# Inputs of phase two loaded during the last unit of phase one, and two waits moved

## The diff under test

In the last unit of phase one SyncE also issues seven loads: y, z and x of chunks 0 and 1 at steps 20 to 37, and the output projection's weights at step 48. They go into buffers of phase one that the last unit no longer uses (half of `xc`, `win`, `tap_diag`, `xb`), and phase two keeps y, z, xr and w_out in those. Its rows of z are therefore 515 elements apart. The identity matrix is kept, too, and not made again. SyncE no longer waits for the stores of y and z at the end of the first block; it does so in phase two, ahead of the load of chunk 2. ScalarE takes silu of chunks 0 and 1 one behind the other, and VectorE gates chunk 1 ahead of the router's weights of chunk 0.

```diff
+CHUNK_LOAD_AT = (20, 23, 26, 29, 34, 37)
+W_OUT_AT = 48
...
+        ident = kept("ident", [P, P])
+        tap_diag = kept("tap_diag", [P, CT, TAPS, P])
+        xb = kept("xb", [P, TT, DM])
+        io = kept("io", [P, CT, T])
+        win = kept("win", [P, 2, CT, T + HALO])
+        xc = kept("xc", [P, 2, CT, TC])
+        ys = kept("ys", [P, TC])
+        y2 = xc[:, 0, :, :].rearrange("p (s h) (w e) -> p s (h w) e", s=2, w=2)
+        z2 = win[:, :, :, 0:T]
+        xr2 = tap_diag[:, :, :, :].rearrange("p (s a) (b k) n -> p s (a b) (k n)", s=2, b=2)
+        w_out2 = xb[:, :, :]
+        in_loaded = [sem(f"in2_loaded{k}") for k in (0, 1)]
+        w_out_loaded = sem("w_out_loaded")
+        y_stored = sem("y_stored")
+        z_stored = [sem(f"z_stored{m}") for m in range(CT)]
...
+                def load_chunk(part):
+
+                    c, what = divmod(part, 3)
+                    if part == 0:
+                        for m in range(CT):
+                            sp.wait_ge(z_stored[m], 16 * (NCH - 2))
+                        sp.wait_ge(skip_added, CT * (NU - 1))
+                        sp.wait_ge(dx_ready, CT * (NU - 1))
+                        freed(sp, ("conv", NU - 1, 2 * CT - 2))
+                        freed(sp, ("conv", NU - 1, 2 * CT - 1))
+                    if what == 0:
+                        sp.dma_start(y2[:, c, :, :], y_dram[c].rearrange("p (t e) -> p t e", e=DI)).then_inc(in_loaded[c], 16)
+                    if what == 1:
+                        sp.dma_start(z2[:, c, :, :], z_dram[c].rearrange("p (m t) -> p m t", t=T)).then_inc(in_loaded[c], 16)
+                    if what == 2:
+                        sp.dma_start(xr2[:, c, :, :], x_chunk[c, :, :, :]).then_inc(in_loaded[c], 16)
+
+                def load_w_out():
+
+                    full(sp, ("turn", front_of(NU - 1), 1))
+                    sp.dma_start(w_out2, out_w.rearrange("(k p) e -> p k e", p=P)).then_inc(w_out_loaded, 16)
...
+                    if v is None and j in CHUNK_LOAD_AT:
+                        load_chunk(CHUNK_LOAD_AT.index(j))
+                    if v is None and j == W_OUT_AT:
+                        load_w_out()

                 store_y(GROUPS - 1)
-                sp.wait_ge(y_stored, 32 * GROUPS)
-                for m in range(CT):
-                    sp.wait_ge(z_stored[m], 16 * NCH)
...
-        ident = sb("ident2", [P, P])
-        w_out = sb("w_out", [P, CT, DM])
...
-        y = sb("y", [P, 2, TT, DI])
-        z = sb("z", [P, 2, CT, T])
         yg = sb("yg", [P, CT, T])
-        xr = sb("xr", [P, 2, TT, DM])
...
             def load(c, slot):
                 for dst, src in ((y, y_dram), (z, z_dram)):
-                    sp.dma_start(dst[:, slot, :, :].rearrange("p t n -> p (t n)"), src[c, :, :]).then_inc(in_loaded[slot], 16)
+                    sp.dma_start(dst[:, slot, :, :], src[c, :, :].rearrange("p (t n) -> p t n", n=T)).then_inc(in_loaded[slot], 16)
                 sp.dma_start(xr[:, slot, :, :], x_chunk[c, :, :, :]).then_inc(in_loaded[slot], 16)
 
-            load(0, 0)
-            sp.dma_start(w_out[:, :, :], out_w.rearrange("(k p) e -> p k e", p=P)).then_inc(w_loaded, 16)
             sp.dma_start(w_gate[:, :, :], gate_w.rearrange("(k p) e -> p k e", p=P)).then_inc(w_loaded, 16)
             sp.dma_start(b_gate[:, :], gate_b.partition_broadcast(P)).then_inc(w_loaded, 16)
             sp.dma_start(b_exp[:, :], expert_b).then_inc(w_loaded, 16)
-            load(1, 1)
             for e in range(NE):
                 sp.dma_start(w_exp[:, :, e * DM:(e + 1) * DM], expert_w[e].rearrange("(k p) e -> p k e", p=P)).then_inc(e_loaded, 16)
+            sp.wait_ge(y_stored, 2 * 16 * CT * NCH)
+            for m in range(CT):
+                sp.wait_ge(z_stored[m], 16 * NCH)
             sp.wait_ge(v_ready, 2)
             load(2, 0)
...
-            nc.gpsimd.memset(ident[:, :], 0.0).then_inc(made, 1)
             nc.gpsimd.memset(half_power[:, :], -0.5)
             for e in range(NR):
-                nc.gpsimd.memset(first_key[:, :, e], 16.0 - e)
-            pool.wait_ge(made, 1)
-            nc.gpsimd.affine_select(out=ident[:, :], in_=ident[:, :], compare_op=ALU.not_equal, fill=1.0,
-                                    base=0, pattern=[[-1, P]], channel_multiplier=1).then_inc(made, 1)
+                last = nc.gpsimd.memset(first_key[:, :, e], 16.0 - e)
+            last.then_inc(made, 1)
...
-            pe.wait_ge(made, 2)
             turn(0, 0)
-            pe.wait_ge(w_loaded, 16 * 4)
+            pe.wait_ge(w_out_loaded, 16)
             project(0)
             transpose(0, 0)
+            pe.wait_ge(w_loaded, 16 * 3)
             router(0, 0)
             turn(1, 1)
...
                     silu(c + 2, slot)
+                    nc.scalar.preload_act_table_set(EXP_AND_LOG)
 
             def silu(c, slot):
 
                 act.wait_ge(in_loaded[slot], loads_of(c, slot))
                 nc.scalar.activation(z[:, slot, :, :], z[:, slot, :, :], ACT.Silu).then_inc(z_ready, 1)
-                nc.scalar.preload_act_table_set(EXP_AND_LOG)
 
             silu(0, 0)
+            silu(1, 1)
+            nc.scalar.preload_act_table_set(EXP_AND_LOG)
             head(0, 0)
-            silu(1, 1)
             run(act, body)
...
-            dve.wait_ge(made, 2)
             gate(0, 0)
             residual(0, 0)
             moments(0, 0, 0)
             norm(0, 0, 0, v)
-            dve.wait_ge(w_loaded, 16 * 4)
+            dve.wait_ge(w_loaded, 16 * 3)
             logits(0)
+            gate(1, 1)
+            dve.wait_ge(made, 1)
             for stage in range(4):
                 weights(0, 0, stage)
-            gate(1, 1)
             run(dve, body)
```

More of the change, by code:

```diff
@@ L182, in sem, with kept @@
             return ctx.enter_context(nc.semaphore(name))
+        def kept(name, shape):
+            return ctx.enter_context(nc.sbuf_tensor(name, shape, fp32))
+        ident = kept("ident", [P, P])
[13 more added lines that the diff above has]
+        z_stored = [sem(f"z_stored{m}") for m in range(CT)]
         with ExitStack() as one:
@@ L189, in pb @@
                 return one.enter_context(nc.psum_tensor(name, shape, fp32))
-            ident = sb("ident", [P, P])
             w_in = sb("w_in", [P, KC, 2 * DI])
@@ L195, in mamba_moe @@
             taps = sb("taps", [P, 2, CT, TAPS])
-            tap_diag = sb("tap_diag", [P, CT, TAPS, P])
             skip = sb("skip", [P, 2, CT])
@@ L207, in mamba_moe @@
             series_b = sb("series_b", [P, 1])
-            xb = sb("xb", [P, TT, DM])
             sq = sb("sq", [P, 2, TT])
@@ L212, in mamba_moe @@
             xnT = sb("xnT", [P, KC, T])
-            io = sb("io", [P, CT, T])
-            win = sb("win", [P, 2, CT, T + HALO])
-            xc = sb("xc", [P, 2, CT, TC])
             rows = sb("rows", [64, TC])
@@ L225, in mamba_moe @@
             carry = sb("carry", [P, CT, NS])
-            ys = sb("ys", [P, TC])
             y_fwd = sb("y_fwd", [P, TC])
@@ L258, in mamba_moe @@
             xi_stored = [sem(f"xi_stored{m}") for m in range(CT)]
-            z_stored = [sem(f"z_stored{m}") for m in range(CT)]
             win_loaded = [sem(f"win_loaded{k}") for k in (0, 1)]
@@ L290, in mamba_moe @@
             y_taken = sem("y_taken")
-            y_stored = sem("y_stored")
             fwd_loaded = sem("fwd_loaded")
@@ L1273, in _, with experts @@
                 steps(unit)
-        experts(nc, sem, x_chunk, out_chunk, y_dram, z_dram, out_w, gate_w, gate_b, expert_w, expert_b)
-def experts(nc, sem, x_chunk, out_chunk, y_dram, z_dram, out_w, gate_w, gate_b, expert_w, expert_b):
+        experts(nc, sem, x_chunk, out_chunk, y_dram, z_dram, ident, y2, z2, xr2, w_out2, in_loaded, w_out_loaded, y_stored, z_stored,
+                 gate_w, gate_b, expert_w, expert_b)
+def experts(nc, sem, x_chunk, out_chunk, y_dram, z_dram, ident, y, z, xr, w_out, in_loaded, w_out_loaded, y_stored, z_stored,
+            gate_w, gate_b, expert_w, expert_b):
     fp32 = mybir.dt.float32
@@ L1339, in experts @@
         made = sem("made2")
-        in_loaded = [sem(f"in2_loaded{k}") for k in (0, 1)]
         e_loaded = sem("e2_loaded")
```

## What the kernel has to compute

```python
def mamba_dir(xi, z, ...):            # once forward, once on the reversed sequence
    xc = silu(causal_dwconv(xi))
    dt, Bm, Cm = split(xc @ xproj_w.T)
    delta = softplus(dt @ dtproj_w.T + dtproj_b)
    h = exp(delta * A) * h + (delta * xc) * Bm      # scan over time, 16 states a channel
    return ((h * Cm).sum(-1) + D * xc) * silu(z)
xi, z = split(rmsnorm(x) @ in_proj_w.T)             # x is (4, 2048, 256), xi and z have 512 channels
y = 0.5 * y_forward + 0.5 * y_backward
x = layernorm(x + y @ out_proj_w.T + x)
p = softmax(x @ gate_w.T + gate_b)                  # 8 experts and 2 null ones, best 2 taken, renormed
x = layernorm(x + sum_e combine[e] * (x @ expert_w[e] + expert_b[e]))
```

## Where the time went without the edit

| what | value |
| --- | --- |
| time, median of 3 | 4033.94 us (4033.59 to 4055.47) |
| the profiled execution, its own time | 4033.18 us |
| its span in the profile | 4031.4 us |
| busy share, whole span | TensorE 88%, VectorE 89%, ScalarE 74%, GpSimd 78% |
| mean DMA rate, whole span | 196 GB/s |
| last y store issued, first phase | 3283.00 us |
| first matmul of the experts | about 3325 us |

### Profiler output for the unedited kernel

One profiled execution on the slowest core, in us unless ns is written; L12 is line 12 of the kernel. 1 busy time (PEld: TensorE's weight loads), 2 busy tenths in 40 slices (PEclk: granted clock), 3 DMA queues, 4 the chain that ended last, 5 costly groups with the idle time before them and its releaser, 6 DMA issues. The chain is left out here.

```text
span 4031.4 us, 57038 instructions
## 1 busy us (share of the span) xinstructions
PE 3536.9 (88%) x18464; PEld 2393.0 (59%) x18464; DVE 3581.8 (89%) x3197; ACT 2977.0 (74%) x5864; POOL 3160.5 (78%) x1469
## 2 busy tenths in 40 slices
PE   7888898988888988988898989888888769999998
PEld 3666666656566666656566666666666555555554
DVE  3999999999999999999999999999999966767666
ACT  5989899989898999898989998988898841111110
POOL 2999999999999999999999999999999950000000
PEclk9999999999999999999999999999999879999999
DMA  4666677666666776666667767666666561211110
GB/s 148 222 226 216 232 240 240 229 227 231 221 219 226 241 238 232 224 236 224 224 222 244 241 228 236 226 217 223 223 220 218 207 225 63 89 63 63 65 66 16
DMA packets 342916, 791.36 MB, mean 196 GB/s; under 512 B 31928, under 2 KB 159424, under 8 KB 337376
## 3 DMA queue, kind: packets, MB, share of 16 engines
q1 hardware_dynamic: 342624, 787.84, 57.8%
HBM read 708.05 MB, written 79.69 MB: 195 GB/s over the span
## 5 line engine op out<-in xcount | busy, mean ns | idle before, releaser
L1228 POOL TENSOR_TENSOR c_sb<-state,c_sb 128x1024 f32<-128x1024 f32 x1024 | 2398.0, 2371 | 66.6 <-DVE state L1121 64.8
L668 PEld LDWEIGHTS y_ps<-ident,c_sb 128*128 128x128 f32 x8192 | 977.8, 146 | 416.4 <-issue 249.2
L668 PE MATMUL y_ps<-ident,c_sb 128*128 128x128 f32 x8192 | 1112.1, 282 | 60.7 <-POOL c_sb L1228 56.7
L941 ACT ACTIVATE decay<-delta,neg_a 128x1024 f32<-128x1024 f32 x912 | 1036.2, 1140 | 160.0 <-DVE state L1121 147.6
L1121 DVE TENSOR_TENSOR_SCAN state<-decay,carry,u_ps 128x1024 f32<-128x1024 f32 x456 | 1058.0, 2339 | 18.9 <-PE u_ps L656 7.9
L1121 DVE TENSOR_TENSOR_SCAN state<-decay,u_ps 128x1024 f32<-128x1024 f32 x456 | 1031.6, 2280 | 20.5 <-PE u_ps L656 9.5
L931 ACT ACTIVATE dxs<-dxT,bT 128x128 f32<-128x128 f32 x2688 | 819.4, 391 | 3.4 <-issue 0.4
L1099 DVE TENSOR_TENSOR u_ps<-dx,u_ps 128x1024 f32<-128x1024 f32 x576 | 697.8, 1211 | 58.9 <-PE u_ps L628 52.4
L656 PE MATMUL u_ps<-ident,dxs 128*128 128x128 f32 x2688 | 395.3, 295 | 208.4 <-DVE state L1121 137.4
L1420 POOL TENSOR_SCALAR rs<-mv 128x4 f32<-128x4 f32 x32 | 7.3, 230 | 695.4 <-DVE mv L1594 695.4
L568 PE MATMUL work<-win,tap_diag 128*128 128x512 f32 x1024 | 493.9, 600 | 36.7 <-ACT delta L885 22.4
(11 more groups left out here) (144 smaller groups left out, 3831.8 us busy)
## 6 DMA issues: line engine op xcount, KB each, us to landing
c_sb<-bc_rows SPq DMA_DIRECT2D x1024, 512.0 KB, 6.0
decay<-bc_rows SPq DMA_DIRECT2D x112, 512.0 KB, 4.0
win<-xi_all SPq DMA_DIRECT2D x23, 1030.0 KB, 8.1
y_half<-ys SPq DMA_DIRECT2D x64, 256.0 KB, 4.5
z_all<-io SPq DMA_DIRECT2D x64, 256.0 KB, 5.5
y_fwd<-y_half SPq DMA_DIRECT2D x64, 256.0 KB, 5.2
y_all<-ys SPq DMA_DIRECT2D x64, 256.0 KB, 4.5
y<-y_all SPq DMA_DIRECT2D x16, 1024.0 KB, 4.9
```

Source lines behind the costliest of these rows:

```text
L668: last = nc.tensor.matmul(y_ps[:, k * P:(k + 1) * P], c_sb[:, r % CRING, k * P:(k + 1) * P], ident[:, :], is_transpose=True, start=(n == 0 ...
L941: nc.scalar.activation(decay[:, s % DECAYS, :], delta[:, g % 2, :], ACT.Exp, scale=neg_a[:, unit_of(u)[2], m, n:n + 1]).then_inc(decay_rea ...
L1228: nc.gpsimd.tensor_tensor(out=c_sb[:, s % CRING, :], in0=state[:, s % RING, :], in1=c_sb[:, s % CRING, :], op=ALU.mult).then_inc(hc_ready, 1)
```

## Forecast, written ahead of the run

The prediction took the seam as bound by no engine but by the first chunk's lone, late chain; 10.9 + 1.4 + 0.9 = 13.2 us, 0.3% of 4033.94, gave 4021 us, with a range of 4014 to 4028.

## Timing with the edit

New time over old: 0.995, so faster.

| | before | with the change |
| --- | --- | --- |
| median | 4038.03 us (6 runs, 4032.59 to 4055.47) | 4021.37 us (6 runs, 4015.98 to 4022.84) |
| profiled execution's span | 4031.4 us | 4016.9 us |

The ratio is 0.995 with a 95% interval of 0.993 to 0.997: the change is faster by 0.5%, and by the interval by less than 1%.

What follows compares the result with a forecast made beforehand.

Steps and rivals of the forecast that it cites:

- a lone chain that starts late: Seam between the phases: no engine bounds it; the first chunk's chain runs alone, its first silu released by the load of x.
- "10.9 us earlier" for the first silu: Seam: without the wait for the store and the loads behind it, the first silu starts near 3285.6, 10.9 us earlier.
- "1.4 us" for the gate ahead of the router's weights: Second projection: the gate no longer stands behind the router's small operations, so TensorE's 1.39 us wait for it should go.
- "0.9 us" for the clock: First projection: shorter idle time ahead may let it run at the better rate, 0 to 1.8 us, half counted, 0.9.
- "At most 1 or 2 us of delay" in the last unit: Last unit of phase one: the seven loads moved there cost at most 1 or 2 us, DMA engines being 0.61 busy.
- The strongest way to the other side: Last unit: each of seven loads stops the scan for 8.4 us, costing 59 us, about 4080 us; slower by over 1%: 0.02.

## Looking back

### Why the prediction was right, and where it was off

The prediction gave 4021 us; the median is 4021.37. It read the seam, the passage from phase one to phase two, as a lone chain that starts late, and that was right. But the steps of its sum were less exact than the total, and one of them, the clock, was wrong. All times at the seam count from the issue of the last y store.

**The main cause.** The time fell because the first chunk's y, z and x are in place when phase two begins. Before, the first silu started 13.5 us behind the issue of the last y store, having waited 8.3 us for the load of x; with the change it starts at 3.2 us. With the loads of this one chunk alone put back into phase two, the silu fell back to 12.1 us and the first chunk's result from 84.0 to 90.9 us behind that store; with this chunk alone loaded early, and the second chunk and the weights in phase two, it stood at 84.0 again. The second chunk and the projection's weights loaded early moved nothing that a mark in the trace shows.

At the seam the result came 11.8 us earlier (95.8 to 84.0). With all seven loads put back into phase two it stood at 91.0, so 6.9 us hang on them: they bring the silu forward by 9.1 us (12.2 to 3.2), and the first projection gives 1.7 of that back (7.14 us with the loads in phase two, 8.83 with them early). The other 4.9 us (95.8 to 91.0) came without any early load: 1.3 at the silu, as the wait for the stores was out, 1.8 in the first projection (8.94 to 7.14), 1.4 by the earlier gate, and 0.3 that no run took apart. The kept identity matrix and the order of the two silus were not put back alone.

**"10.9 us earlier" for the first silu.** Right in kind: 10.4 us. Phase two began 1.9 us behind the last store's issue and not 1.3 (the issue takes 1.23 us, and some 0.65 more pass before the next block's first instruction). In the parts: with the wait for the stores put back, the silu stands 2.05 us later, at 5.2; the other 8.3 us are the loads. (Taken the other way round, the loads are 9.1 and the wait 1.3.) What the prediction left out is that the wait's 2 us don't reach the end. With the wait back the first chunk's result came at 84.08 us, against 84.04 without it, in the main since the first projection then ran at full clock, 7.14 us instead of 8.83. So leaving out the wait gained nothing at that mark: what it gave at the start, the clock took back behind it. With the wait back the sum of the seam is 8.3 for the silu, 1.8 for the first projection (8.94 to 7.14) and 1.4 for the gate, 11.5 us against 11.8 measured.

The page of the Trainium skill on ScalarE ("ScalarE: Activation LUTs", What ACT_TABLE_LOAD costs) gives about 1.28 us for the load of a table set and about 1.38 us more for a drain. The trace agrees on the first, 1.28 us; the silu started 1.29 us behind the start of the table load, so here no drain stood between the two.

**"1.4 us" for the gate ahead of the router's weights.** The gate is VectorE's product of y and silu of z, here that of the second chunk, which the second projection waits for. Right: with the gate put back alone, the first chunk's result came 1.4 us later and TensorE waited 1.42 us for the gate again.

**"0.9 us" for the clock.** This step failed: it gave 0.1 us and not 0.9, as the first projection took 8.94 us before and 8.83 with the change. The prediction took the shorter idle time ahead for a better chance of the full clock. In the trace TensorE is idle for 3.0 us at the seam, and its clock is at 1.2 GHz when the turn of y (its transposes) starts; it rises to 2.4 at the end of the turn, falls during the projection, and rises again. The turn of y and the projection have another 2.3 us of idle between them, and the projection and the transposes behind it 5.7 us. When all three were filled with transposes that nobody reads, the clock stayed at 2.4 GHz, the projection took 7.14 us, the router's matmuls 1.93 instead of 3.56, and the result came 4.4 us earlier. So there was more to win than the 1.8 us that the prediction saw, but the runs don't show which of the gaps has to go for it. The Trainium skill ("TensorE: Matmul & The Clock Gate", Part 1) puts it as "the default state is throttled, and activity releases the throttle"; the trace agrees: the clock was at 1.2 GHz behind 3.0 us of idle, and at 2.4 throughout where the idle was filled.

**"At most 1 or 2 us of delay" in the last unit.** Not contradicted, and not shown either. In three of five profiled executions with the first chunk's loads in the last unit, that unit took 242.8 to 243.0 us, as in the three without them (242.4 to 243.0). In the other two it took 245.4 and 245.9, some 2.7 us more. Both of these, and none of the others, show GpSimd waiting 0.7 or 1.2 us for a row of C from DRAM in that unit, and VectorE's scans waiting 1.6 or 2.4 us at once for TensorE further on. The order of the two in the trace and the granted clock, down to 1.2 GHz between them, suggest that one led to the other; no run took the link apart, and none showed that the loads made the row late. Scatter is the rival: from the twelfth to the sixteenth y store of phase one, where all eight kernels do the same work and load nothing early, five executions took 198.9 us and three 201.5 to 201.6, one of these with a row of C 0.8 us late and two with no late row of C. Two long units of five, against none of three, are no proof of a cost. The strongest way to the other side, seven loads that each hold up the scan for 8.4 us, would have cost 59 us and happened in no run.

**The sum.** The prediction's 10.9 + 1.4 + 0.9 = 13.2 us stands against 11.8 at the seam: 10.4 for the silu, 0.1 for the clock, 1.4 for the gate. The medians differ by 16.7 us and the two spans by 14.5. What is beyond the seam is scatter as far as the runs tell: the last unit began anywhere from 3036 to 3045 us in eight profiles of kernels that do the same work up to there, and from the first chunk's result to the end it took 648.7 to 654.3 us. The interval of the ratio, 12 to 28 us, has its lower end at about the seam's 11.8; with the wait put back, which left the seam at 84.1, it was 10 to 19 us. With the seam overstated by 1.4 us and whole times that scatter by more, that forecast and median agree within half a microsecond is luck.

### What to carry to other kernels

At a seam between two phases, look for the load that the first chain of the new phase waits for, and load just that into buffers that the old phase has left; what was wanted later, here the second chunk and the weights, could be loaded later at no cost that a mark showed. Count such a gain from a mark both traces share, such as the last store's issue, since whole spans scatter by more than the gain. Before a longer unit is put down to a change, compare units that the change doesn't touch. Where TensorE's clock falls and rises, microseconds moved ahead of a matmul needn't come out behind it.

### What the runs showed that wasn't expected

- Leaving out the wait for the last stores moved the start of phase two by 2.05 us and the first chunk's result by 0.04 us: with the wait left out the clock fell to 1.2 GHz in the first projection, and with the wait in place it didn't.
- 104 transposes that nobody reads, 11.8 us of TensorE's time in its idle stretches, made the first chunk's result 4.4 us earlier.
- The time between the same two y stores, with the same work between them, was 198.9 us in five executions and 201.5 to 201.6 in three. The last unit was as uneven, 242.4 to 243.0 us in six executions and 245.4 and 245.9 in two, so whether the first chunk's loads cost anything there stays open.
